# A one-core gated cross-attention and experts kernel: the first experts' preparation inside the attention's tail, routing weights a tile earlier, the last tile's sums in rows

## The edit

In the first cross-attention's last two steps TensorE now also turns the rows for the experts (turns named F in the ring of four banks) and multiplies all tiles but the last by the router; ScalarE copies them to rT there. GpSimd normalises tiles 0 to 5 inside its attention loop, VectorE tiles 6 and 7 behind its steps 7 and 8, and the statistics are finished in four groups instead of two. FX and rT are therefore allocated beside the expert weights. After the barrier one router product is left; the arithmetic of the places loses three small VectorE operations ahead of the positions. In the last stage, the steps of the routing weights are joined to the units one to two half-tiles earlier, and the turn of the weights moves from the end of the third to the end of the second tile. In the last tile the sums so far are copied and turned to rows in PSUM (`sums_in_rows`) and the last products are made in rows (`down_in_rows`, 256 columns each), so that nothing is turned after them; X is updated and stored in 4 pairs of tiles instead of 8 single tiles.

```diff
...
@@ -115,6 +115,8 @@
...
         WE = sb("WE", [P, E0, EW], where=w0)
+        FX = sb("FX", [P, B, D], where=w0)
+        rT = sb("rT", [P, C, T], where=w0)
...
@@ -141,8 +143,6 @@
...
         e = ExitStack()
-        FX = sb("FX", [P, B, D], where=e)
-        rT = sb("rT", [P, C, T], where=e)
         xs_s = [sb(f"xs_s{i}", [P, D], where=e) for i in range(2)]
...
@@ -362,8 +362,14 @@
...
             late = [] if n == 0 else [("K", n + 2, "A")], [] if n == 0 else [("V", n + 2, "D")]
-            return [("cxT", n - 1, "A"), *((f"P{i}", n, "A") for i in range(4)), ("O", n - 1, "D"),
-                    *late[0], ("oT", n, "A"), ("Q", n + 2, "A"), *late[1], ("cx", n, "D"), ("xT", n + 3, "A"), *early]
+            def routed(*bs):
+                return [("F", b, "A") for b in bs]
+            last, end = n == B - 1, n == B
+            return [*(routed(0, 1) if last else []), ("cxT", n - 1, "A"), *((f"P{i}", n, "A") for i in range(4)),
+                    *(routed(4) if end else []), ("O", n - 1, "D"), *late[0], ("oT", n, "A"), ("Q", n + 2, "A"), *late[1],
+                    *(routed(2, 3) if last else []), ("cx", n, "D"), ("xT", n + 3, "A"), *early, *(routed(5, 6, 7) if end else [])]
...
@@ -401,6 +407,11 @@
...
                 m.then_inc(ring_done, 1)
+        def router_product(b):
+            for c in range(C):
+                m = nc.tensor.matmul(PS[:, 2, b * E0:(b + 1) * E0], rT[:, c, b * S:(b + 1) * S], rw[:, c, 0:E0], start=(c == 0), stop=(c == C - 1))
+            return m
...
@@ -504,6 +515,17 @@
...
+            def router(b):
+                read("F", b)
+                router_product(b)
+            def routed_turn(b):
+                if b < MOST:
+                    pe.wait_ge(Es.n_done, b + 1)
+                else:
+                    pe.wait_ge(Es.n_last, b - MOST + 1)
+                rows_to_columns("F", b, FX[:, b, :])
             def input_turn(b):
...
@@ -517,13 +539,20 @@
...
                 for n in steps():
+                    last, end = n == B - 1, n == B
                     if has(n + 1):
                         scores(n + 1)
+                    if last:
+                        routed_turn(0)
+                        routed_turn(1)
                     if has(n - 1):
...
                             pt(n, i)
+                    if end:
+                        routed_turn(4)
+                        router(1)
                     if has(n - 1):
...
@@ -534,8 +563,24 @@
...
                         rows("V", n + 2, D, m_.cT[(n + 2) % CTX])
+                    if last:
+                        routed_turn(2)
+                        routed_turn(3)
                     if has(n):
                         values_back(n)
+                    if last:
+                        pe.wait_ge(late_in, 48)
+                        pe.wait_ge(s.sub_done, 2 * B)
+                        router(0)
+                    if end:
+                        routed_turn(5)
+                        router(2)
+                        router(3)
+                        routed_turn(6)
+                        for b in range(4, 7):
+                            router(b)
+                        routed_turn(7)
                     if has(n + 3):
...
@@ -645,13 +690,23 @@
...
+            def routed(b):
+                nc.scalar.activation(rT[:, :, b * S:(b + 1) * S], turn("F", b)[:, 0:D].rearrange("p (c s) -> p c s", c=C), ACT.Copy).then_inc(s.act_free, 1)
             if L == 0:
                 for n in steps():
+                    last, end = n == B - 1, n == B
+                    if last:
+                        routed(0)
+                        routed(1)
                     if has(n - 1):
...
                             pt(n, i)
+                    if end:
+                        for b in range(4, B):
+                            routed(b)
                     if n == -1:
...
@@ -661,6 +716,9 @@
...
                         value_rows_back(n)
+                    if last:
+                        routed(2)
+                        routed(3)
                     if has(n + 2) and n != -1:
...
@@ -701,7 +759,7 @@
         EARLY, MOST, FIRST = B // 2, B - 2, 2
-        POWERS = [("ln1", 0, EARLY), ("ln1", EARLY, B), ("ln2", 0, MOST), ("ln2", MOST, B), ("ln3", 0, FIRST), ("ln3", FIRST, B),
+        POWERS = [("ln1", 0, EARLY), ("ln1", EARLY, B), ("ln2", 0, EARLY), ("ln2", EARLY, MOST), ("ln2", MOST, MOST + 1), ("ln2", MOST + 1, B), ("ln3", 0, FIRST), ("ln3", FIRST, B),
                   ("ln4", 0, B)]
...
@@ -794,10 +852,12 @@
...
                     input_moments(ch, [b1 for _, b1 in INPUTS].index(b + 1))
-                elif L == 0 and b >= MOST - 1:
+                elif L == 0 and b in (EARLY - 1, MOST - 1, MOST, B - 1):
                     ch.link(stats)
-                    if b == MOST - 1:
-                        moments(ch, 0, MOST)
+            def routed_row(b):
+                powered(dve, "ln2", b)
+                ln_scale(FX[:, b, :], X[:, b, :], b).then_inc(Es.n_last, 1)
...
@@ -813,8 +873,18 @@
...
                         output(n - 1)
+                    if n == B - 1:
+                        moments(ch, MOST, MOST + 1)
                     if has(n):
                         normalise(n)
+                    if n == MOST - 1:
+                        moments(ch, 0, EARLY)
+                    if n == MOST:
+                        moments(ch, EARLY, MOST)
+                    if n == B - 1:
+                        routed_row(MOST)
+                moments(ch, MOST + 1, B)
+                routed_row(B - 1)
                 return
...
@@ -891,6 +961,12 @@
...
                     residual(n + 1)
+                if not L and n in (EARLY, MOST):
+                    b0 = n // MOST * EARLY
+                    power(pool, "ln2", b0)
+                    for b in range(b0, n):
+                        powered(pool, "ln2", b0)
+                        ln_scale(FX[:, b, :], X[:, b, :], b, nc.gpsimd).then_inc(Es.n_done, 1)
                 if L and n in (3, 5):
...
@@ -932,19 +1008,30 @@
...
-        def loop_tiles(eng, body, j0=0):
+        def loop_tiles(eng, body, j0=0, last=0):
...
                 body(j, j % 2, j // 2)
-            with eng.Fori(0, (J1 - SJ) // 2) as i:
+            n = (J1 - SJ) // 2
+            with eng.Fori(0, n - last) as i:
                 body(2 * i + SJ, 1, i + 1)
                 body(2 * i + SJ + 1, 0, i + 2)
+            if last:
+                body(J1 - 2, 1, n)
+                body(J1 - 1, 0, n + 1)
...
             return PS[:, 4 + 2 * half + c, :]
+        def is_last_tile(j):
+            return isinstance(j, int) and j == J1 - 1
+        def row_bank(b, n=1):
+            return PS[:, 2 + b // 2, b % 2 * D:(b % 2 + n) * D]
...
@@ -1017,6 +1104,22 @@
...
+            def sums_in_rows(half):
+                pe.wait_ge(s.y_out, C * half + C)
+                for b in range(4 * half, 4 * half + 4):
+                    for c in range(C):
+                        nc.tensor.matmul(row_bank(b)[:, c * P:(c + 1) * P], yT[:, c, b * S:(b + 1) * S], ident[:, :], start=(b % 2 == 0 and c == 0), stop=False, is_transpose=True, skip_group_check=True)
+            def down_in_rows(u, half, par, split):
+                pe.wait_ge(s.w_split, split)
+                pe.wait_ge(s.lo_done, u + 1)
+                for t in range(4):
+                    cols = slice(t * S, (t + 1) * S)
+                    m = three(pe, row_bank(4 * half + t), hhh[half][:, cols], hhl[half][:, cols], wh[par][:, 2 * D:3 * D], wl[par][:, 2 * D:3 * D], False, True, skip_group_check=True)
+                    if t % 2:
+                        m.then_inc(s.yt_done, 1)
             def tile(j, par, cnt):
...
@@ -1026,23 +1129,22 @@
...
                             logits_back()
-                    if half:
+                    if half and is_last_tile(j):
+                        sums_in_rows(0)
+                        down_in_rows(u - 1, 0, par, 4 * j + 4)
+                    elif half:
                         down(u - 1, 0, par, 4 * j + 4)
...
                         down(u - 1, 1, 1 - par, 4 * j)
-                if isinstance(j, int) and j == SJ - 1:
+                if isinstance(j, int) and j == SJ - 2:
                     pe.wait_ge(s.cw_done, 1)
...
-            loop_tiles(pe, tile)
-            pe.wait_ge(s.lo_done, 2 * J1)
-            fill(5, 2)
-            rows_pe(pe, yT, s.y_out, s.yt_done, s.tile_out, 0, B // 2)
-            down(2 * J1 - 1, 1, (J1 - 1) % 2, 4 * J1)
-            rows_pe(pe, yT, s.y_out, s.yt_done, s.tile_out, B // 2)
+            loop_tiles(pe, tile, 0, 1)
+            sums_in_rows(1)
+            down_in_rows(2 * J1 - 1, 1, (J1 - 1) % 2, 4 * J1)
...
@@ -1069,15 +1171,20 @@
...
                         nc.scalar.activation(lgT[:, :], PS[:, 3, 0:2 * S], ACT.Copy).then_inc(s.lgt_ready, 1)
+                    if is_last_tile(j):
+                        act.wait_ge(s.d_done, u - 1)
+                        for c in range(C):
```

(79 more changed lines are left out.)

## The program it belongs to

```python
x = x + tanh(g_xattn[0]) * L0_xattn(layernorm(x), ctx)
x = x + tanh(g_ffn[0]) * L0_ffn(layernorm(x))
x = x + tanh(g_xattn[1]) * L1_xattn(layernorm(x), ctx)
x = x + tanh(g_ffn[1]) * L1_ffn(layernorm(x))

def L0_ffn(x):                       # x is 1024 x 256
    route = sigmoid(x @ router_w)    # 8 experts, the best one is taken
    e = argmax(route, axis=1)
    h = silu(x @ gate_w[e]) * (x @ up_w[e])
    return (h @ down_w[e]) * max(route, axis=1)

def L1_ffn(x):
    x = x + self_attention(rmsnorm(x))
    t = rmsnorm(x)
    topv, topi = top_k(softmax(t @ gate_w.T), 6)
    cw[row, topi] = topv / sum(topv)
    hh = silu(g) * u                 # g, u: every expert on every row
    routed = einsum('eti,edi,te->td', hh, ed_w, cw)
    shared = silu(t @ sg_w.T) * (t @ su_w.T) @ sd_w.T
    return x + routed + shared
```

## The kernel as it stood

| what | value |
|---|---|
| time, median of 3 runs | 795.14 us (794.88 to 799.07) |
| the profiled execution's own time | 796.58 us |
| its span in the trace | 794.8 us |
| TensorE busy | 753.7 us (95%) |
| VectorE, ScalarE, GpSimd busy | 422.7, 343.6, 241.2 us |
| share of the chain that ended last | PE 81%, ACT 6%, DVE 5%, POOL 4%, DMA 2% |
| granted TensorE clock at 75 to 85 us, 90 to 100 us | 1.00, 0.50 |
| granted TensorE clock at 600 to 605, 605 to 610, 610 to 615 us | 1.00, 0.90, 0.76 |
| DMA share at 605 to 610 us | 1.00 |
| a 512-column matmul of the experts' product (mean) | 392 ns |

### Its profile

One profiled execution on the slowest core, in us unless ns is written; L12 is line 12 of the kernel. 1 busy time (PEld: TensorE's weight loads), 2 busy tenths in 40 slices (PEclk: granted clock), 3 DMA queues, 4 the chain that ended last, 5 costly groups with the idle time before them and its releaser, 6 DMA issues.

```text
span 794.8 us, 13507 instructions
## 1 busy us (share of the span) xinstructions
PE 753.7 (95%) x4632; PEld 614.7 (77%) x4633; DVE 422.7 (53%) x817; ACT 343.6 (43%) x813; POOL 241.2 (30%) x290
## 2 busy tenths in 40 slices
PE   8998898999968988999999999999998999999996
PEld 7887755666646767888988998898776888888885
DVE  6787262121367883454354445436553666656564
ACT  3887202222228874454445445455442333232232
POOL 5210040000246564723222321312232443434330
PEclk9999689999979999999999999999999999999999
DMA  9960031111210001101100101010004333433321
GB/s 327 421 241 2 1 106 41 52 40 46 94 34 2 2 1 35 35 21 53 35 20 33 53 20 33 25 55 21 20 21 123 98 120 106 116 115 112 119 73 53
DMA packets 25670, 58.03 MB, mean 73 GB/s; under 512 B 3600, under 2 KB 14480, under 8 KB 24352
## 3 DMA queue, kind: packets, MB, share of 16 engines
q1 hardware_dynamic: 24864, 55.42, 21.4%
q0 software_dynamic: 768, 2.10, 0.8%
HBM read 51.41 MB, written 6.09 MB: 72 GB/s over the span
## 4 chain that ended last, share of the span: by engine, by line
PE 81%; ACT 6%; DVE 5%; POOL 4%; DMA 2%; issue 2%; ACTq 0%; SPq 0%; DVEq 0%; POOLq 0%
PE PS L338 15%; PE PS L340 15%; PE PS L339 15%; PE PS L1569 7%; PE PS L1301 7%; PE PS L1316 3%; PE PS L434 3%; PE PS L476 2%; PE PS L467 2%; PE PS L334 2%; PE PS L440 2%; PE PS L1575 2%; PE PS L489 1%; POOL Z L758 1%; ACT x_probT L602 1%
## 5 line engine op out<-in xcount | busy, mean ns | idle before, releaser
L338 PE MATMUL PS<-tTh,wh 128*128 128x512 f32 x200 | 78.4, 392 | 1.4 <-ACT act_s L1068 0.9
L1074 ACT ACTIVATE hhh<-hh 128x512 fp32r<-128x512 f32 x50 | 31.6, 632 | 108.0 <-DVE hh L1100 100.1
L340 PE MATMUL PS<-tTh,wl 128*128 128x512 f32 x200 | 77.9, 389 | 0.0
L339 PE MATMUL PS<-tTl,wh 128*128 128x512 f32 x200 | 77.8, 389 | 0.0
L592 DVE TENSOR_TENSOR hhl<-hh,hhh 128x512 fp32r<-128x512 f32 x50 | 52.3, 1047 | 34.9 <-ACT hhh L1074 34.9
L1680 ACT ACTIVATE sm<-sm,nmx 128x128 f32<-128x128 f32 x128 | 49.7, 391 | 37.8 <-DVE nmx L1743 37.8
L1168 POOL TENSOR_TENSOR wl<-wraw,wh 128x512 fp32r<-128x512 f32 (+1 forms) x50 | 58.8, 1175 | 8.4 <-POOL wh L1166 7.9
L592 DVE TENSOR_TENSOR oTl<-PS,oTh 128x512 fp32r<-128x512 f32 x32 | 22.1, 692 | 71.6 <-ACT oTh L1674 71.6
L1166 POOL CAST wh<-wraw 128x512 fp32r<-128x512 f32 (+1 forms) x50 | 25.7, 514 | 113.6 <-PE PS L340 109.5
L1783 POOL CAST ah<-araw 128x512 fp32r<-128x512 f32 (+1 forms) x32 | 16.2, 506 | 134.4 <-PE PS L340 134.4
L1301 PE MATMUL PS<-WE,xsT 128*128 x120 | 56.4, 593 | 0.1
(11 more groups left out here) (252 smaller groups left out, 1825.4 us busy)
## 6 DMA issues: line engine op xcount, KB each, us to landing
WE<-moe SPq DMA_DIRECT2D x8, 1536.0 KB, 14.2
wraw<-moe SPq DMA_DIRECT2D x25, 384.0 KB, 3.0
araw<-attn SPq DMA_DIRECT2D x16, 384.0 KB
cwb<-cw_d SPq DMA_DIRECT2D x20, 256.0 KB, 3.9
WX<-wx SPq DMA_DIRECT2D x2, 1024.0 KB, 7.9
avraw<-attn_v SPq DMA_DIRECT2D x8, 256.0 KB
xs_d<-zeros SPq DMA_DIRECT2D x1, 1920.0 KB, 17.4
xs_s<-xs_d SPq DMA_DIRECT2D x15, 128.0 KB, 2.0
```

The source lines that it names most:

```text
L338: nc.tensor.matmul(out, wh_, xh_, start=first, stop=False, **kw)
L339: nc.tensor.matmul(out, wh_, xl_, start=False, stop=False, **kw)
L340: return nc.tensor.matmul(out, wl_, xh_, start=False, stop=last, **kw)
L1074: nc.scalar.activation(hhh[half][:, :], hh[half][:, :], ACT.Copy).then_inc(s.hi_done, 1)
```

## A guess before measuring

The prediction took TensorE to set the pace nearly everywhere, with wins only where it waits or does serial work. Its terms, 7.5 + 0.6 + 4.3 - 0.5 + 4 = 15.9 us saved, gave 779 us, range 775.5 to 784.5 us.

## On the chip

Run time went down by 2.4%.

| | before | after |
|---|---|---|
| median time | 796.39 us (4 runs, 794.88 to 799.07) | 778.39 us (4 runs, 778.13 to 782.88) |
| ratio | | 0.9764 (95% interval 0.9729 to 0.9799) |
| span of the profiled execution | 794.8 us | 776.4 us |
| TensorE busy | 753.7 us | 742.0 us |
| mean granted clock | 0.978 | 0.991 |

The account below looks back on a forecast made before the run.

Parts of the forecast that it names:

- the three places: Where TensorE waits or does serial work: opening of the experts, first routed tile, end; the change can win only there.
- The opening: Opening of the experts, from the attention's last statistics to the exponent of the router's result: about 7.5 of 11.8 us go.
- The work that remained: Opening of the experts: last tile's moments, power, scaling, turn, copy and one router product still follow, estimated at 4 us.
- The added work: Attention's tail: it fits TensorE's and ScalarE's idle time, and the attention ends within 0.5 us of before.
- The place arithmetic: Ahead of the scatter: three VectorE operations less give 0.6 us.
- The routing weights: First routed tile: weights come a tile (about 8 us) sooner, so the wait and slow products go, 4.3 us.
- The new wait at the weights' turn: Turn of the weights: VectorE's closer packed steps may cost 0.5 us of a new wait.
- The end: Between last low part and last sum, 7.1 us: twelve shorter products and one wide addition remain, about 3; 4 us go.
- the last store: At the kernel's end, after the last sum: it stays, with no gain counted.
- The other side: Added turns and copies stretch attention's end, clock falls, packed steps stall first tiles, weight loads bound row products: 800 us; slower 0.015.

## Looking back

### Why the prediction was right, and which of its terms were off

The time was forecast at 779 us (775.5 to 784.5) and measured at 778.39. The forecast saved 15.9 us; by the medians 18.0 us went (796.39 to 778.39), by the two traces 18.4 us (794.8 to 776.4). The direction and the three places were right: the stretches that it named gave 16.84 us in the traces, 0.9 more than forecast, and 1.56 us came from stretches that it put at nothing. That the time was met within 1 us is partly luck: the forecast counted from 795.14 us, a median of three runs, and with the fourth the median of the kernel before was 796.39.

**The main cause.** The largest part lies at the opening of the first experts. From the end of the attention's last statistics to the rows' positions the kernel before took 18.95 us and the changed one 9.32. Two things make up these 9.6 us. With nothing moved, and only idle products in TensorE's waits of the attention's tail so that the granted clock stayed at 1.00 until the router products were done, that way took 13.84 us (13.89 us in a second kernel of this kind). So 5.1 us of the profiled executions' difference are the clock, which in the kernel before was at 0.50 (1.2 GHz of 2.4) from 87 to 103.5 us, and the 4.5 us from 13.84 to 9.32 are work that left the path: turns, copies, router products and the place arithmetic. With all router products put back behind the barrier and the rest left in the tail, the way from the statistics to the exponent took 7.48 us instead of 3.23, and to the positions 13.93 instead of 9.32.

**How firm the clock's part is.** It changes from execution to execution. The opening as before, run with the other two parts of the change, took 15.88 us to the positions, with router products of 4.45 us instead of 6.83: the clock fell to 0.50 there too, but was back at 1.00 from 92 to 95 us, while most of these products ran. There idle products saved 2.0 us and not 5.1 on that way. By the medians the idle products were worth 3.7 us on the kernel before and 1.9 us here. The changed kernel's own opening took 10.2 and 10.3 us in two executions of kernels with the same opening, in which the clock was at 0.50 from 90 to 95 us, against 9.32 with 0.66. So with less matmul work behind the barrier an earlier fall of the clock cost 1 us, where it had cost 2 to 5. In the kernel before TensorE had been busy for 5.85 of the 10 us from 75 to 85 ahead of the fall; with the idle products in its waits it was busy for 8.9, and 85 to 90 us stood at 1.00. The Trainium skill, page "TensorE: Matmul & The Clock Gate", section "What's actually happening", says that the array is throttled by default and that activity releases it; the trace agrees in that busier stretches kept 1.00. It does not order every case: of three executions in which TensorE was busy for 4.41 us of 80 to 85 us and for 4.42 or 4.43 of 85 to 90 us, one stayed at 1.00 in the latter and two fell, to 0.84 and 0.90.

**The opening: 7.5 us forecast, 8.60 measured.** The work that remained was put at 4 us and took 3.23; taken from 11.83 us, 4 us would have left 7.8 and not 7.5. With the clock's earlier fall the same opening took 3.73 and 3.85 us in two other executions, so the estimate of 4 us was close. The added work was said to fit into idle time of the tail, and it did: from the first attention scores to the last statistics four executions with the work in the tail took 71.38 to 71.40 us, and two with the old opening 72.05 and 72.04, so the tail became 0.65 us shorter, where its end was forecast within 0.5 us of before. 0.45 us of that is there at the normalisation of step 7: the statistics' last steps now stand behind it.

**The place arithmetic: 0.6 us forecast, 1.03 measured.** Three operations less gave 0.62 us. The other 0.41 us came from the two small place products, which the idle products behind the router no longer held up. That part is the clock's: in three other executions with the changed arithmetic, in which these idle products ran wholly at 0.50, the stretch took 6.45 us, only 0.67 less than the 7.12 of before. The forecast had the lasting part right.

**The routing weights: 4.3 less 0.5 forecast, 3.34 measured.** The wait of TensorE (3.14 us) and the slow products behind it (0.63 us instead of 0.39) went. In the kernel before the weights' transfer was issued at 602.63 us, when VectorE was all but ready for them (603.06), and took 4.7 us; in the changed kernel it was issued 8.7 us ahead of its use. The new wait at the weights' turn was 1.22 us, not 0.5: this is the term that the forecast had least right. The closer steps on VectorE end 1.2 us after TensorE is ready for them; two of them took 0.62 and 0.68 us, where the same two took 0.29 in the kernel before, and both began while GpSimd was splitting weights. A third of the same size, begun when one of GpSimd's operations was over and the next just beginning, took 0.29. The first six low-part subtractions of this stage in the kernel before show the same: 0.69 us for the three that began with no GpSimd operation running, 0.89, 1.31 and 1.36 us for the three that began while one ran. That this overlap is the reason is read from these rows and was not isolated. Undoing this part gave back 4.64 us in the trace, more than 3.34, as the old wait itself varies (3.14, 4.17 and 4.46 us in three executions).

**The end: 4 us forecast, 3.87 measured.** From the last low part to the end it was 9.46 us, and is 5.59. Undoing this part alone brought 9.46 back. Two misses cancel here: the way to the last addition's end fell from 7.06 to 2.64 us, by 4.4 and not by 4, and the last store, said to stay as it was, grew from 2.4 to 2.95 us. So the fewer stores are no part of the gain.

**A term that was missing: 1.03 us between the positions and the self-attention.** The only operation that the change adds there is one of 0.16 us on VectorE. The same stretch took 215.2 to 217.2 us over eight executions, 215.4 to 216.9 with the old opening and 215.2 to 217.2 with the new, with dips of the granted clock at differing places. It belongs to the execution and not to the change.

**The other side.** A slower end was held possible through a stretched tail and stalled first tiles, 800 us. The tail was not stretched and the stall was 1.2 us. The parts add: with the routing weights and the end alone, and the opening as before, their two stretches were as short as in the changed kernel (39.65 and 5.58 us against 39.67 and 5.59), and the kernel was 8.4 us faster than the kernel before by the medians, near the 7.2 us that these two stretches gave in the whole change (3.34 and 3.87).

### What to carry to other kernels

Serial small work that stands between two stages is worth moving into the waits of the stage before, and the gain is more than its duration where it ran at a low granted clock; split the two by filling the same waits with idle products and nothing moved, and take more than one execution of the kernel before, as the clock's share came out at 5.1 us against one and at 2.0 against another. When steps are packed closer to make a result sooner, price the wait at the new meeting point by the longest durations that such steps show beside other engines' work, not by the shortest (here 0.68 us against 0.29). Compare stretches between the same two points of both traces, as whole spans of the same code differ by the first load and by the clock.

### What the runs showed of the hardware

- The same 32 router records of 8 columns took 6.83 us with the granted clock at 0.50, 4.88 and 4.45 with it at 1.00 for a part of them, and 3.64 at 1.00; the code in front of the 6.83 and the 4.45 was the same.
- The kernel before took 795.6 to 804.0 us over 13 executions on one chip, with a mean granted clock of 0.978 to 0.982 in the three fastest and 0.972 in the two slowest.
- In one execution the first attention weights landed 0.7 us later than in the kernel before and the clock was down at the first products (0.83 from 10 to 20 us); it was 2.1 us behind at the first scores. In three others they landed 0.6, 0.9 and 1.4 us later and the clock stayed at 1.00; these were 0.6, 0.9 and 1.4 us behind.
- VectorE's subtraction of two SBUF tiles of 128x512 took 0.69 us where no GpSimd operation was running as it began and 0.89 to 1.36 us where one was (the first six of the last stage, in the kernel before).
- 256-column products of the last tile followed each other every 0.12 us, half of the 0.23 us of the 512-column ones, with a 0.19 us weight load in front of each, which overlapped the product before: twelve of them took 1.66 us, as long as six of 512 columns.
